# Tokenizer and the start of attention in one block

## The diff under test

The tokenizer's buffers now lie in the upper part of `ws`, the place of the experts' split weights, so that they can live beside those of the attention. The two blocks of preparation become one, and the pairs go into the attention's large block, ahead of and between the steps of its start-up. The experts' first biases come by one contiguous load and a turn on TensorE instead of eight loads in 4-byte pieces.

```diff
-def tokenizer(env, ctx):
+def tokenizer(env):
...
+    ws = env["ws"]
+    room = ws[:, :, :, :, :, :, :].rearrange("p e c w d s n -> p (e c w d s n)")
+    at = [10 * 8 * 512]
...
+    def prepare_sync(sp):
...
+        sp.dma_start(b1_rows[:, :], b1.rearrange("e (c p) -> (e c) p", p=128)).then_inc(b1_in, 16)
...
+    def prepare_scalar(act):
...
+        act.wait_ge(b1_ps, 1)
+        act.copy(b1s[:, :, :].rearrange("p e c -> p (e c)"), ps[:, 7, 0:E * FC])
...
+        pe.transpose(ps[:, 7, 0:E * FC], b1_rows[:, :], ident[0:E * FC, 0:E * FC]).then_inc(b1_ps, 1)
...
@@ attention, the block of set-up
             @block.sync
             def _(sp):
+                tok["prepare_sync"](sp)
                 for k, w in enumerate((W_uq, W_uk, W_uv)):
                     for r in range(2):
                         sp.dma_start(wu[r * LOW:(r + 1) * LOW, k, :], w).then_inc(up_in, 16)
-                load_ln(sp, 0)
...
-                load_res(sp, 0)
                 sp.wait_ge(masks_made, 1)
...
+                sp.wait_ge(tok["zero_out"], 16)
                 sp.wait_ge(ccol_in, 64)
                 sp.wait_ge(masks_copied, 16 * 6)
...
             @block.scalar
             def _(act):
-
+                tok["prepare_scalar"](act)
...
             @block.gpsimd
             def _(pool):
-
+                tok["prepare_gpsimd"](pool)
...
-                for k in range(2):
-                    dve.wait_ge(up_high, k + 1)
...
+                tok["prepare_vector"](dve)
+
+            @block.tensor
+            def _(pe):
+                tok["prepare_tensor"](pe)
...
@@ attention, the large block: SyncE
+                tokens = tok["main_sync"](sp)
+                h_stored = tok["h_stored"]
+                tokens(0)
+                sp.wait_ge(h_stored[0], 16)
+                load_ln(sp, 0)
+                load_res(sp, 0)
+                with sp.Fori(1, 5) as e:
+                    tokens(e)
+                sp.wait_ge(h_stored[1], 16)
                 ahead(-1)
+                for e in range(5, E):
+                    tokens(e)
+                for u in range(2):
+                    sp.wait_ge(h_stored[u], 16 * E)
                 ahead(0)
@@ ScalarE
+                tokens = tok["main_scalar"](act)
+                tokens(0, True)
+                with act.Fori(1, 5) as e:
+                    tokens(e)
                 ln1(0)
+                tokens(5)
+                tokens(6, only=(0,))
                 copy_turned(xt_ps, 0, xnt, xn_turned)
+                tokens(6, only=(1,))
                 ln1(1)
+                tokens(7, only=(0,))
                 round_c(0)
+                tokens(7, only=(1,))
                 copy_turned(xt_ps, 1, xnt, xn_turned)
@@ VectorE
+                tokens = tok["main_vector"](dve)
+                dve.memset(ps[:, BO_, 0:S], 0.0)
+                tokens(0, True)
+                for k in range(2):
+                    for r in COPIES:
+                        dve.tensor_tensor(wul[k][0:LOW, :, :, r, :],
...
+                with dve.Fori(1, 4) as e:
+                    tokens(e)
                 ln1_stats(0)
+                tokens(4)
+                tokens(5)
                 dve.wait_ge(xn_ready, 1)
                 ln1_stats(1)
+                tokens(6)
                 split_c(0)
+                tokens(7)
@@ TensorE
+                hidden, tokens = tok["main_tensor"](pe)
+                hidden(0, 0)
+                tokens(0, True, False)
+                with pe.Fori(1, 6) as e:
+                    tokens(e, False, False)
                 pe.wait_ge(xn_ready, 1)
                 turn(xn, xt_ps)
+                tokens(6, False, False)
                 pe.wait_ge(xn_turned, 1)
                 pe.wait_ge(proj_in, 16 * 7)
                 compress(0)
+                tokens(7, False, True)
                 pe.wait_ge(xn_ready, 2)
                 pe.wait_ge(c_split, 1)
                 turn(xn, xt_ps)
+                pe.wait_ge(up_low, 1)
                 project(0, 0)
...
+                pe.wait_ge(tok["h_ready"], 2 * E)
                 for b in range(5):
                     body(b, b % 2, b, False)
```

More of the change, by code:

```diff
@@ L88, in build @@
         env = dict(locals())
-        tokenizer(env, ctx)
+        env["tok"] = tokenizer(env)
         attention(env)
         experts(env)
-def tokenizer(env, ctx):
+def tokenizer(env):
     nc, ps, ident, identb = env["nc"], env["ps"], env["ident"], env["identb"]
@@ L99, in tokenizer @@
     NJ = IC + DC
[L100 to L158, removed]
-                for k in range(2):
[L160 to L232, removed]
-                    for u in range(2):
-                        sp.wait_ge(h_ready, 2 * e + u + 1)
-                        sp.dma_start(acc[bass.ds((2 * e + u) * S, S), :].rearrange("(t p) d -> p t d", p=TT),
-                                     hout[u][:, :, :]).then_inc(h_stored[u], 16)
-                with sp.Fori(0, E) as e:
-                    pair(e)
-                for u in range(2):
-                    sp.wait_ge(h_stored[u], 16 * E)
-                sp.wait_ge(b1_in, 16 * E)
-            @block.scalar
-            def _(act):
-                def pair(e, first):
-                    for u in range(2):
-                        act.wait_ge(hid_ps, 2 * e + u + 1)
-                        if not first:
-                            act.wait_ge(h_ps, 2 * e + u - 1)
-                        act.activation(hid[u][:, :, :].rearrange("p (k c) n -> p k (c n)", k=2),
-                                       ps[:, 2 * u:2 * u + 2, 0:2 * S], ACT.Silu).then_inc(hid_ready, 1)
-                pair(0, True)
-                with act.Fori(1, E) as e:
-                    pair(e, False)
-            @block.vector
-            def _(dve):
-                def pair(e, first):
-                    for u in range(2):
-                        dve.wait_ge(h_ps, 2 * e + u + 1)
-                        if not first:
-                            dve.wait_ge(h_stored[u], 16 * e)
-                        dve.tensor_copy(hout[u][:, :, :].rearrange("p t d -> p (t d)"),
-                                        ps[0:TT, 4 + u, :]).then_inc(h_ready, 1)
-                pair(0, True)
-                with dve.Fori(1, E) as e:
-                    pair(e, False)
-            @block.tensor
-            def _(pe):
-                def hidden(s, u):
-                    for c in range(IC):
-                        mm = pe.matmul(ps[:, 2 * u + c // 2, (c % 2) * S:(c % 2 + 1) * S],
-                                       wt[:, c * 128:(c + 1) * 128], xt[:, bass.ds(s * S, S)], start=True, stop=True)
-                    mm.then_inc(hid_ps, 1)
-                def output(s, u, first):
-                    if not first:
-                        pe.wait_ge(h_ready, s - 1)
-                    for t in range(2):
-                        o = ps[0:TT, 4 + u, t * D:(t + 1) * D]
-                        pe.matmul(o, xt[:, bass.ds(s * S + t * TT, TT)], wt[:, IC * 128:NJ * 128],
-                                  start=True, stop=False)
-                        if t == 0:
-                            pe.wait_ge(hid_ready, s + 1)
-                        for c in range(IC):
-                            mm = pe.matmul(o, hid[u][:, c, t * TT:(t + 1) * TT], wot[:, c, :],
-                                           start=False, stop=c == IC - 1)
-                    mm.then_inc(h_ps, 1)
-                def pair(e, first, last):
-                    hidden(2 * e + 1, 1)
-                    output(2 * e, 0, first)
-                    if not last:
-                        hidden(2 * e + 2, 0)
-                    output(2 * e + 1, 1, first)
-                hidden(0, 0)
-                pair(0, True, False)
-                with pe.Fori(1, E - 1) as e:
-                    pair(e, False, False)
-                pair(E - 1, False, True)
@@ new lines, in tokenizer, with sb @@
+    ws = env["ws"]
+    room = ws[:, :, :, :, :, :, :].rearrange("p e c w d s n -> p (e c w d s n)")
+    at = [10 * 8 * 512]
+    def sb(name, shape, dt):
+        size = 2 if dt is F32 else 1
+        n = size
+        for k in shape[1:]:
+            n *= k
+        a = room[0:shape[0], at[0]:at[0] + n]
+        at[0] += (n + 31) // 32 * 32
+        if dt is F32:
+            a = a.bitcast(F32)
+        if len(shape) == 3:
+            a = a.rearrange("p (a b) -> p a b", b=shape[2])
+        return a
@@ new lines, in tokenizer @@
+    b1_rows = sb("b1_rows", [E * FC, 128], F32)
+    xin = sb("xin", [TT, NT, PATCH], F32)
+    xres = sb("xres", [TT, NT, PATCH], F32)
+    xst = sb("xst", [TT, NT, KX], BF16)
+    win = sb("win", [128, NJ, 2 * PATCH], F32)
+    wres = sb("wres", [128, NJ, PATCH], F32)
+    wst = sb("wst", [128, NJ, KX], BF16)
+    bin_ = sb("bin", [128, NJ], F32)
+    bout = sb("bout", [128, DC], F32)
+    bsum = sb("bsum", [128, NJ], F32)
+    bres = sb("bres", [128, NJ], F32)
+    won = sb("won", [128, DC, I], F32)
@@ new lines, in tokenizer @@
+    xt = sb("xt", [KX, NT * TT], BF16)
```

(180 more changed lines are left out.)

## What the kernel has to compute

```python
# tokenizer: patches of 16 samples, with a mask of ones beside them
hid = silu(einsum('bnf,if->bni', x_cat, W_h) + b_h)          # 512 wide
h = einsum('bni,hi->bnh', hid, W_o) + b_o + einsum('bnf,hf->bnh', x_cat, W_r) + b_r
# attention: 16 heads of 16, causal, queries, keys and values through a rank of 64
x = layernorm(h)
c_q, c_kv = x @ W_dq, x @ W_dkv
Q, K, V = c_q @ W_uq, c_kv @ W_uk, c_kv @ W_uv
h = h + (softmax(causal(Q K^T / 4)) V) @ W_o
# experts: 8, of which each token takes 2
x = layernorm(h)
gates = top2(softmax(x @ router_w + router_b))
h = h + sum_e gates_e * (gelu(x @ w1[e] + b1[e]) @ w2[e] + b2[e])
```

## Where the time went without the edit

| | before |
|---|---|
| median of 3 runs | 1096.87 us (1096.43 to 1097.65) |
| profiled execution | 1095.72 us, span 1093.8 us, mean granted clock 0.951 |
| TensorE busy (PE) | 966.3 us, 88% of the span |
| VectorE busy (DVE) | 670.7 us, 61% |
| ScalarE busy (ACT) | 538.7 us, 49% |
| GpSimd busy (POOL) | 256.3 us, 23% |

### Its profile

How to read it: one execution, slowest core, us unless ns; L and a number is a source line. 1 busy time by engine, 2 the same in 40 slices (tenths; PEclk the granted TensorE clock), 3 DMA queues, 4 the chain that set the end, 5 groups by cost and what they waited for, 6 DMA issues and landing times. The chain is left out here.

```text
span 1093.8 us, 28711 instructions
## 1 busy us (share of the span) xinstructions
PE 966.3 (88%) x9286; PEld 810.6 (74%) x9287; DVE 670.7 (61%) x1802; ACT 538.7 (49%) x1057; POOL 256.3 (23%) x299
## 2 busy tenths in 40 slices
PE   3992488999999999999997889999999999999990
PEld 3882366777777777777775678989898989898980
DVE  3112267788888888888885545555555555555550
ACT  2221267888877877878776132323232323232320
POOL 0002000022222122222222502423232323232322
PEclk9997579999999999999998899999999999999995
DMA  3122101222222223322222432323232323232316
GB/s 43 57 64 76 41 20 50 64 85 86 85 77 78 81 77 86 87 85 78 75 86 74 146 114 41 56 43 56 43 57 42 57 42 57 42 58 41 59 22 169
DMA packets 79652, 73.80 MB, mean 67 GB/s; under 512 B 27260, under 2 KB 71094, under 8 KB 79414
## 3 DMA queue, kind: packets, MB, share of 16 engines
q1 hardware_dynamic: 51286, 53.04, 17.5%
q0 software_dynamic: 19424, 19.01, 10.4%
q10 hardware_dynamic: 8896, 1.15, 0.7%
HBM read 43.08 MB, written 33.98 MB: 70 GB/s over the span
## 5 line engine op out<-in xcount | busy, mean ns | idle before, releaser
L1482 ACT ACTIVATE hg<-ps,b1s 128x256 f32<-128x256 f32 x312 | 122.2, 474 | 276.2 <-PE ps L1624 276.2
L1624 PE MATMUL ps<-xs,ws 128*128 128x256 bf16 x1872 | 210.6, 273 | 0.3 <-DVE xs L1513 0.3
L1639 PE MATMUL ps<-ws,hs 128*128 x1872 | 210.6, 273 | 0.0
L1624 PEld LDWEIGHTS ps<-xs,ws 128*128 x1872 | 183.1, 98 | 21.7 <-issue 0.5
L1639 PEld LDWEIGHTS ps<-ws,hs 128*128 128x128 bf16 x1872 | 183.2, 98 | 20.8
L1585 POOL DMA_INDIRECT acc<-yt,target x78 | 127.7, 1638 | 48.6 <-issue 48.6
L802 POOL TENSOR_TENSOR rstd<-var_e,minus_half 125x2 f32<-125x2 f32 x33 | 25.7, 778 | 379.6 <-DVE var_e L912 379.6
L661 ACT ACTIVATE p<-ps 125x752 f32<-125x752 f32 x128 | 102.1, 797 | 18.4 <-PE ps L1160 16.8
L1526 DVE CAST hs<-hg 128x1024 bf16<-128x1024 f32 x78 | 54.2, 695 | 81.3 <-ACT hg L1482 81.3
L1528 DVE TENSOR_TENSOR hs<-hg,hs 128x1024 bf16<-128x1024 f32 x78 | 95.6, 1225 | 2.7
L677 ACT ACTIVATE qs<-ps 2x500 fp32r<-2x500 f32 x128 | 74.1, 579 | 33.2 <-PE ps L1192 31.5
(11 more groups left out here) (215 smaller groups left out, 1594.4 us busy)
## 6 DMA issues: line engine op xcount, KB each, us to landing
wraw<-in_L_ffn_w SPq DMA_DIRECT2D x128, 128.0 KB
tile_in<-rows SPq DMA_DIRECT2D x39, 272.0 KB, 3.0
h_ln<-acc SPq DMA_DIRECT2D x17, 250.0 KB
acc<-hout SPq DMA_DIRECT2D x16, 250.0 KB
h_new<-acc SPq DMA_DIRECT2D x16, 250.0 KB
acc<-h_new SPq DMA_DIRECT2D x16, 250.0 KB
out<-acc SPq DMA_DIRECT2D x1, 4000.0 KB, 14.8
rows<-p SPq DMA_DIRECT2D x5, 272.0 KB
```

Of the source, the lines that this page charges most:

```text
L1482: ins = act.activation(hg[u][:, j, :], hidden(j), ACT.Gelu, bias=b1s[:, bass.ds(e, 1), j])
L1624: mm = pe.matmul(hidden(j), w, xs[u][:, c, xp, :], start=n == 0, stop=n == 3 * DC - 1)
L1639: mm = pe.matmul(ps[:, BY + u, t * D:(t + 1) * D], hs[u][:, j, hp, t * 128:(t + 1) * 128], w, start=j == 0 and hp == 0 and wp == 0, stop=j ...
```

## A guess before measuring

Bounds: TensorE in the pairs until 89.75 us, then 37.9 us of almost unoverlapped drain, set-up and start-up chain. 1096.9 - 28 (earlier projections) - 2 (faster clock) gives 1067 us, range 1060 to 1075.

## Measured

The kernel now needs 3.0% less time.

The changed kernel takes 1063.88 us (median of 4 runs, 1062.12 to 1065.8) against 1097.26 us for the kernel before on the same chip: a ratio of 0.9696, with a 95% interval of 0.9674 to 0.9717. The profiled execution took 1064.99 us, its span is 1063.2 us.

What follows compares the result with a forecast made beforehand.

Steps and rivals of the forecast that it cites:

- The set-up gives back 7 us in the first block: First block: the moved set-up ends it at about 28 us, against 20.8 before, giving back about 7 us.
- The sum: Prediction's arithmetic: first block to about 28 us, plus 69 and 3 to first projection; 28 and 2 us saved overall.
- TensorE pays only for the matmuls of the steps, 3 us: Between the last pairs: batch 0's layer norms and compression cost TensorE only matmuls, about 1.7 us plus 0.5 per turn.
- First projection at about 100 us, 28 us saved: Start of attention's projections: about 28 + 69 + 3 = 100 us instead of 127.7, 28 us saved.
- On the fast clock for a part of the chain, 2 us: Behind the first projection: TensorE, coming straight from the pairs, runs partly on the fast clock, estimated 2 us saved.
- Loop and experts stay as they are: Attention's steady loop and the experts: claimed unchanged, with no time gained or lost.
- The feared other side: First block and pairs: full 18.5 us set-up, about 14 of waits, some 8 of blocked stores; near 1099 us; slower 0.03.

## Review

### Why the prediction was right

**The main cause.** The kernel gained because TensorE no longer stands idle between tokenizer and attention. Before, 37.9 us lay between its last matmul of the pairs (89.75 us) and the first projection (127.68 us): the drain of the stores (the wait until they have landed), the set-up block, and the chain of layer norms, turns (transpositions on TensorE) and compression. In the changed kernel only one turn of 0.59 us stands between the last pair's matmuls and the projection, which begins at 98.48 us. That is 29.2 us earlier, and the spans differ by 30.6 us. Undoing the change in steps divides the 29.2 us. With only the set-up moved into the first block (and the place of the buffers and the load of the biases), the first projection began at 119.55 us, 8.1 us earlier than before. With the pairs also put into attention's block, the steps still behind them, it began at 110.10 us: 9.5 us more, which were the drain and the load that no longer follow each other. With the steps woven between the pairs it began at 98.48 us: 11.6 us more. In medians the same three steps are 1097 to 1090.6, 1082.2 and 1063.9 us. The order is the same; the last step is larger in time than on the path before the first projection, and the surplus goes with a lower granted clock of TensorE far behind the edit, whose reason stays open. Taken back alone from the finished kernel, the move of the set-up cost 7.2 us before the first projection, close to the 8.1 us that it gave as the first step.

**"The set-up gives back 7 us in the first block."** Right in kind, a little too much. The sum put the set-up at nearly its old length, 18 us, behind the end of SyncE's own list at 10.1 us; the pairs began at 26.38 us, 5.6 us later than before, and not at 28. SyncE's list from the first weights to the last mask takes 13.7 us in the first block (10.90 to 24.64), against 14.9 us before, and the last masks land faster: 1.8 us after their issue, against 3.0 to 3.6 us before, where the list had two loads of 250 KB from `acc` that are now elsewhere. With the set-up in a block of its own, still without these two loads, the masks landed in 1.8 us too. That the copies at the end of SyncE's list set the end of the first block is shown: with the six copies issued by ScalarE, the pairs began at 21.58 us.

A copy at the end of a block's list is paid to its landing: the pairs began 1.7 us after the last issue ended (24.64 to 26.38). The Trainium skill, "DMA: Bandwidth & Descriptors", section "Anatomy of one DMA — SWDGE (gpsimd) path", gives a transfer issued by GpSimd a fixed cost of about 2 us, most of it the wait for the written bytes to be confirmed. The 1.8 us of these 16 KB copies is near that figure, but they went through SyncE's queue, and no run here splits the time into its parts.

One part of the change was not tried by itself: the biases of the experts. Before, ScalarE issued their eight loads until 20.35 us, 0.5 us ahead of the first pair:

```profile
15.17 5.18 ACTq L165 DMA_DIRECT2D b1s<-in_L_ffn_b  x8
```

With the one load, and the set-up in a block of its own, the block behind the preparation began at 19.05 us, 1.8 us before the old start of the pairs. The sum has no term for this; what the old loads would have cost beside the set-up no run shows.

**"TensorE pays only for the matmuls of the steps, 3 us."** Right: with the steps woven in, the pairs' last matmuls end at 98.30 us, against 95.66 us with the steps put behind the pairs, so 2.6 us, and the projection follows 0.2 us later. The compression takes 1.85 us between the pairs and 3.4 to 3.5 us where TensorE had been idle ahead of it. TensorE waited 0.3 us between its first pair and the end of the last.

**"First projection at about 100 us, 28 us saved."** It was 98.48 us, 29.2 us saved. The small miss is that of the first block.

**"On the fast clock for a part of the chain, 2 us."** This was the term that was mis-sized most: it measured 1.1 us (25.4 to 24.3 us from the first projection to the loop). The windows of the changed kernel around the place (stretch, length, busy time and count of PE, PEld, DVE, ACT and POOL, granted clock, DMA share, GB/s) show why:

```profile
79.80:98.10 18.30, 18.30 (x98) 15.66 (x97) 4.65 (x11) 5.06 (x7) 0.89 (x2) 1.00 0.22 67
98.10:102.00 3.90, 2.11 (x22) 1.78 (x20) 2.07 (x3) 1.63 (x3) 0.00 (x0) 1.00 0.24 72
102.00:112.00 10.00, 7.54 (x46) 6.20 (x44) 5.41 (x11) 3.44 (x6) 0.00 (x0) 0.50 0.19 59
```

TensorE comes out of the pairs at the full clock, is idle for nearly half of the next 3.9 us, and does the rest at 0.50. Only the first group of projections ran fast (0.28 us for a matmul; 0.41 us in the second group). The size of this term is not firm: with the masks copied on ScalarE's queue, and with the set-up in a block of its own, the same stretch from the first projection to the loop took 23.3 us, which would make it 2.1.

In these rows the granted clock stands at one of two levels, 1.00 and 0.50; a mean between them, as in the next section, is that of a stretch. The Trainium skill, "TensorE: Matmul & The Clock Gate", Part 1, describes two levels, 1.2 and 2.4 GHz; the shares 0.50 and 1.00 in the windows agree with it.

**"Loop and experts stay as they are."** Right on balance in the two traces: of the 30.6 us, 29.2 lie before the first projection, 1.1 between it and the loop, and 0.3 in all the rest, where the loop was 1.7 us shorter and the part between it and the experts 1.4 us longer. The predicted sum was 30 us; the traces show 30.6, and the medians 33.4. That the sum comes so near the traces is partly luck: the first block came out 1.6 us better than the sum had it, and the clock's term 0.9 us worse. With the steps put behind the pairs, the path alone gives about 1075 us, and the kernel took 1082.2. What the medians have beyond the traces is not explained by any step of the sum; runs of one kernel lie up to 7 us apart, and the loop with the same work took 447.5 to 451.1 us in six traces.

**The feared other side**, a first block longer by the whole 18.5 us of the set-up and steps that stop the pairs, did not come: the block grew by 5.6 us, and TensorE waited 0.3 us in the 72 us from the first pair to the projection, so the steps' results were ready before it asked for them.

### What to carry to other kernels

A chain of small steps that hand work from engine to engine (a load, statistics, a factor, a normalisation, a turn) costs its latency when it stands alone, 14 us here, and hardly more than the matmuls of its turns and products, 2.8 us, when it is woven into the last part of a stage that keeps TensorE busy. Such a weave needs room for both stages' buffers at once and no end of a block between them; a place that is filled late, here the upper part of the experts' weights, can lend it. Work moved into an earlier block is not free there: look for the queue whose list ends last, and spread the list over an idle engine's queue.

### What was not expected of the hardware

Two kernels with the same instructions behind the first projection had different clocks there. With the masks on ScalarE's queue, the 10 us that begin 3.5 us behind the projection ran at 0.80:

```profile
96.41:106.41 10.00, 5.93 (x46) 4.71 (x44) 6.24 (x13) 4.45 (x7) 0.00 (x0) 0.80 0.22 60
```

In the changed kernel the answering stretch (102.00 to 112.00) ran at 0.50 with 7.5 us busy for as many matmuls, and the start-up took 1.0 us more (24.3 against 23.3 us). The order of work was the same, and so were the 3.9 us ahead of the stretch: TensorE busy for 2.1 us at a granted clock of 1.00 in both. And the same 96 matmuls at the experts' start took 10.65 us in four of the six kernels traced, 12.65 us with the steps put behind the pairs, and 12.73 us with the pairs in a block of their own. These kernels reach the place at different times; whether that decides when the clock falls was not tried, and the cause stays open. So differences of 2 to 3 us between kernels of this length are better read from where the stages begin than from the total.
